# The order of the row transposes in an expert layer's block loop

### What is the reference?

```python
x = input_features.reshape(-1, Df)
aff = x @ centroids.T
assign = jnp.argmax(aff, axis=1)
order = jnp.argsort(assign)
xs = x[order]
...
for e in range(nE):
    h = _layernorm(xs, ln_g[e], ln_b[e])
    h = jax.nn.relu(h @ w1[e].T + b1[e])
    ye = xs + h @ w2[e].T + b2[e]
    y = y + jnp.where((es == e)[:, None], ye, 0.0)
out_sorted = alpha * y + (1.0 - alpha) * xs
```

### What was edited?

On TensorE, `turn_rows` of a block moves from directly in front of its own `up` to directly behind the `up` of the block before it, in front of a `down`. On ScalarE, `rows_out` moves with it: it now comes behind `hidden_out` of the block before. The loads, the buffers and the waits inside each helper are as they were.

```diff
                 turn_rows(0, 0)
                 up(0, 0)
+                turn_rows(0, 1)
                 turn_hidden(0, 0)
                 with pe.Fori(0, BLOCKS // 2 - 1) as i:
-                    turn_rows(i, 1)
                     up(i, 1)
+                    turn_rows(i + 1, 0)
                     down(i, 0)
                     turn_hidden(i, 1)
-                    turn_rows(i + 1, 0)
                     up(i + 1, 0)
+                    turn_rows(i + 1, 1)
                     down(i, 1)
                     turn_hidden(i + 1, 0)
-                turn_rows(BLOCKS // 2 - 1, 1)
                 up(BLOCKS // 2 - 1, 1)
...
                 rows_out(0, 0)
                 hidden_out(0, 0)
+                rows_out(0, 1)
                 with act.Fori(0, BLOCKS // 2 - 1) as i:
-                    rows_out(i, 1)
                     relu(i, 0)
                     hidden_out(i, 1)
                     rows_out(i + 1, 0)
                     relu(i, 1)
                     hidden_out(i + 1, 0)
-                rows_out(BLOCKS // 2 - 1, 1)
+                    rows_out(i + 1, 1)
                 relu(BLOCKS // 2 - 1, 0)
```

### What does the profiler show before the change?

How to read it: one execution, slowest core, us unless ns; L and a number is a source line. 1 busy time by engine, 2 the same in 40 slices (tenths; PEclk the granted TensorE clock), 3 DMA queues, 4 the chain that set the end, 5 groups by cost and what they waited for, 6 DMA issues and landing times. The chain is left out here.

```text
span 3322.2 us, 70395 instructions
## 1 busy us (share of the span) xinstructions
PE 2364.1 (71%) x29970; PEld 1488.5 (45%) x29971; DVE 1677.5 (50%) x2238; ACT 1244.0 (37%) x1744; POOL 378.3 (11%) x245
## 2 busy tenths in 40 slices
PE   5762177787567776088885796577777667776998
PEld 2321166676434334056553443365555533433443
DVE  4771722165735665311113434999889544765112
ACT  2662122255255654023331354233333234444332
POOL 1773000000001221300002100000000000222000
PEclk9885589798688988599997898665555578888999
DMA  3115055100010002400001233212110030000000
GB/s 124 76 76 153 11 116 124 68 1 1 26 45 1 0 1 104 166 24 28 28 28 48 85 145 132 56 46 69 45 45 18 19 121 29 0 0 0 13 13 25
DMA packets 200433, 175.24 MB, mean 53 GB/s; under 512 B 43120, under 2 KB 170688, under 8 KB 199648
## 3 DMA queue, kind: packets, MB, share of 16 engines
q1 hardware_dynamic: 197088, 162.79, 16.0%
q0 software_dynamic: 3072, 8.39, 0.8%
HBM read 101.90 MB, written 69.21 MB: 52 GB/s over the span
## 5 line engine op out<-in xcount | busy, mean ns | idle before, releaser
L1859 PE MATMUL moeC_ps_h<-moe_W,top_x_stream 128*128 x320 | 150.0, 612 | 44.4 <-ACT top_x_stream L1910 44.4
L399 PE MATMUL recB_ps_e<-recB_prod,recB_pick_head 128*32 128x224 f32 (+7 forms) x2048 | 128.2, 419 | 68.4 <-DVE recB_prod L625 66.4
L625 DVE TENSOR_TENSOR recB_prod<-recB_aq,recB_decayed 128x2048 f32<-128x2048 f32 (+14 forms) x120 | 163.6, 1363 | 16.1 <-DVE recB_decayed L619 0.5
L1958 DVE TENSOR_TENSOR top_x_stream<-moeC_ps_y,top_x_stream 128x256 f32<-128x256 f32 x40 | 17.0, 425 | 287.6 <-PE moeC_ps_y L1878 287.6
L1878 PE MATMUL moeC_ps_y<-moe_W,top_x_stream 128*128 x640 | 146.4, 382 | 2.6 <-ACT top_x_stream L1923 2.6
L1878 PEld LDWEIGHTS moeC_ps_y<-moe_W,top_x_stream 128*128 128x128 f32 x640 | 122.7, 192 | 36.5 <-issue 21.5
L450 PE MATMUL recB_ps_scan<-recB_R,recB_ZT 64*32 64x32 f32 x4096 | 101.9, 259 | 46.8 <-ACT recB_R L530 20.8
L399 PEld LDWEIGHTS recB_ps_e<-recB_prod,recB_pick_head 128*32 128x32 f32 x2048 | 76.7, 155 | 100.6 <-issue 83.1
L530 ACT ACTIVATE recB_R<-recB_ps_scan 64x512 f32<-64x512 f32 x128 | 69.8, 592 | 133.4 <-PE recB_ps_scan L437 133.4
L450 PEld LDWEIGHTS recB_ps_scan<-recB_R,recB_ZT 64*32 64x32 f32 x4096 | 91.6, 179 | 62.7 <-issue 51.3
L3110 PE MATMUL ffn_ps_h<-top_x_stream,later_w_fc 128*128 (+1 forms) x256 | 114.3, 605 | 5.0 <-ACTq L3141 5.0
(11 more groups left out here) (507 smaller groups left out, 5494.1 us busy)
## 6 DMA issues: line engine op xcount, KB each, us to landing
moe_W<-in_L_ffn_w SPq DMA_DIRECT2D x16, 1024.0 KB
sorted_in<-top_zeros SPq DMA_DIRECT2D x1, 5120.0 KB, 26.9
top_x_stream<-sorted_in SPq DMA_DIRECT2D x40, 128.0 KB, 2.0
sorted_out<-top_x_stream SPq DMA_DIRECT2D x40, 128.0 KB, 1.7
top_x_stream<-in_x SPq DMA_DIRECT2D x1, 4096.0 KB
del_vb<-delA_vb SPq DMA_DIRECT2D x8, 512.0 KB, 2.7
del_q<-delA_y_q SPq DMA_DIRECT2D x8, 512.0 KB, 3.5
del_k<-delA_y_k SPq DMA_DIRECT2D x8, 512.0 KB, 4.3
```

The source lines that it names most:

```text
L399: mm = nc.tensor.matmul(out[rows32(2 * odd + a)], pick_head[:, b, :], two[:, :, C2 * b + a, :, odd, 1:1 + CH - d], start=(b == 0), stop=(b ...
L625: nc.vector.tensor_tensor(out[:, :, :, 0:1 + L], both(aq_in[q][:])[:, :, :, d - 1:CH], decayed[:, :, 0:1 + L].unsqueeze(1).to_broadcast([P ...
L1859: mm = nc.tensor.matmul(ps_h[q][:, 512 * n:512 * n + 512], rowsT[:, q, c, :], W1[:, ds(e, 1), c, 512 * n:512 * n + 512].rearrange("p e f - ...
```

### What were the times without the change?

| what | value |
|---|---|
| time, median of 3 | 3331.58 us (3326.59 to 3332.76) |
| the profiled execution's own time | 3324.01 us |
| its span | 3322.2 us |
| mean granted clock, share of full | 0.802 |
| TensorE busy | 2364.1 us (71%) |
| VectorE busy | 1677.5 us (50%) |
| ScalarE busy | 1244.0 us (37%) |
| up products (L1859), busy | 150.0 us |
| down products (L1878), busy | 146.4 us |

### Faster or slower?

New time over old: 0.9868, so faster.

| what | before | after |
|---|---|---|
| time, median of 4 | 3330.72 us (3326.59 to 3332.76) | 3286.35 us (3277.83 to 3292.34) |
| ratio after to before | | 0.9868, 95% interval 0.9847 to 0.9889 |
| span of the profiled execution | 3322.2 us | 3285.5 us |
| first row turn to last output addition of the loop | 1410.1 to 1792.8: 382.7 us | 1407.3 to 1749.4: 342.1 us |

The kernel is 44.4 us faster in the medians. In the two traces the loop alone gives 382.7 - 342.1 = 40.6 us. (Every loop time here runs from the start of the first row turn to the start of the last addition to an output.)

A forecast was written before the change was run, and what follows sets the result against it. The prediction took TensorE to set the loop's pace, with one hole per block. From 3330.72 us it took 43 us less for the hole, gave back 1 us for late loads, and predicted 3290 us, range 3283 to 3300 us.

The forecast's parts named there:

- The write-back was the hole: Block loop on TensorE: up products idle 1.11 us per block, waiting for ScalarE to write the turned rows back.
- The term 39 x 1.11 us = 43 us: Block loop: the idle time before the up products goes in 39 of 40 blocks; two transposes (0.38 us) stay on the path.
- The term for late row loads, 1 us in all: Row turn in the loop: loads land about half a microsecond early; stalls in some blocks take back 1 us in all.
- Relu in time: Before the down products: Relu ends at 1609.62, ahead of 1610.7, so its wait stays hidden by about a microsecond.
- The clock: TensorE in the loop: almost without a break, yet the granted clock is expected to hold at 1.00.
- The route to a slower kernel: Granted clock 0.87 over a stage of about 344 us adds 51 us, giving about 3340 us; chance of slower 0.02.

### Why the direction and the time came out, and where the sum was wrong

The measured outcome is a kernel 44.4 us faster (3330.72 to 3286.35 us). Its main cause is that the up products no longer wait for ScalarE to write the turned rows back. The page's idle time ahead of them fell from 44.4 us to 1.2 us, and the block loop got 40.6 us shorter in the traces (382.7 to 342.1 us).

**The write-back was the hole: this held.** Doing the write-back twice in the kernel before made the loop 27.6 us longer, 0.70 us for each block, which is the distance between the two write-backs; doing it twice in the changed kernel left the loop at 342.3 us. With the row turn moved only half-way, behind the down products and ahead of the hidden turn, a wait of 0.23 to 0.33 us was left in place of 1.11 us, and the loop gained 32.9 us.

**The term 39 x 1.11 us = 43 us: too small.** The prediction took the idle time as the whole gain and left the two transposes on the path at 0.38 us. With nothing else in the way (the changed order with the row loads issued one output store earlier), a block takes 7.98 us in place of 9.35 us, which is 1.37 us less, and the loop gains 53.4 us. The other 0.26 us a block come from matmuls that now follow one another without a stop: 0.22 us from the row turn to the next products instead of 0.38 us and the idle time, and 3.43 us from the up products to what follows instead of 3.53 us. A shorter stop did not bring them: the kernel with the row turn half-way took 0.81 us of idle time out of each block, left a stop of 0.30 us, and gained 0.84 us a block, and from its up products to what follows it was still 3.53 us. The Trainium skill, "TensorE: Matmul & The Clock Gate", Part 2, says that weight loads may be pulled ahead of matmuls still in flight. The trace agrees: in the kernel with early loads the weights of the down products were loading at 1603.19 us, beside the row turn's matmuls (1603.08 to 1603.46) and before their own first matmul at 1603.30.

**The term for late row loads, 1 us in all: far too small, and it missed the mechanism.** The prediction compared the landing with the start of the turn, found half a microsecond to spare, and allowed for stalls of the turn itself. The turn was indeed on time, 3.44 us behind the start of the up products in short and long blocks alike. But the queue holds at the turn's wait, and the register load of the expert's number for the down products stands behind that wait. It started only when the rows had landed (1603.4 us in a long block), and the down products came 0.8 us after it, at 1604.21 us: 0.53 us late, in every second block. That took back 12.8 of the 53.4 us that the loop would have gained. Two experiments agree on the size: with the row loads issued earlier the loop took 329.3 us, and with the loads as they were but the register load in front of the wait it took 329.4 us, against 342.1 us with the change alone. The Trainium skill, "DMA: Bandwidth & Descriptors", "Latency and other measured facts", gives a `tensor_load` a floor of about 600 ns. This case's TENSOR_LOAD records show 0.30 us for the instruction, and some 0.8 us from its start to the products that use it; the measurement decides.

**The two errors have opposite signs.** 53.4 - 12.8 = 40.6 us, where the prediction had 43 - 1 = 42 us. The total was close because a gain of 10 us that was not seen and a loss of 12 us that was not seen nearly cancel; the sum does not deserve the trust that its result suggests.

**Relu in time: held.** The down products come sooner after the hidden turn, and the prediction found a microsecond to spare. In a block of the loop Relu ran from 1593.72 to 1594.78 us, 0.85 us before the down products at 1595.63. Only the last block's down products waited for Relu, 2.6 us, as they did in the kernel before. ScalarE's own idle time in front of Relu grew to 185.6 us, but it is off the path.

**The clock: held.** TensorE was busy for 196.09 us of a 200 us stretch of the loop, 176.71 us before, and the granted clock was 1.00 in both, its higher level. The stretch of full load in the last stage (100 of 100 us at 1.00) was a good guide. The route to a slower kernel did not open.

**What is left of the total.** The medians differ by 44.4 us and the loops by 40.6 us. Outside the loop the same code took 2939.5 us in the trace before and 2943.4 us in that after, and between 2944.6 and 2952.8 us in the traces of the five trial kernels. A few microseconds of any total are therefore not the loop's, and what moves them is not shown. The changed kernel with two write-backs is a case of it: 3294.6 us, with a loop that had not changed.

### What carries over to other kernels?

When an engine produces something that comes back to it through another engine, measure the whole latency of the round trip (here 1.49 us) and put that much other work between; part of the cover gives about that part of the gain, and the last tenths of a microsecond give more than their idle time. When a wait moves forward in a queue, look at everything behind it that needs a head start: register loads, not only the instruction that waits. A transfer that lands "just in time" for its own reader can still be late for the queue; moving either the load or the register read settles it.

### What did the runs show of the hardware that was not expected?

TensorE's queue can read its registers far ahead: with the row loads issued early, the number for the down products at 1603.30 us was fetched at 1598.8 us, 4.5 us before. Held at the wait for a row load, it loses that lead, and a register load of 0.30 us then costs about 0.5 us in every second block.

Idle time read from the trace understates what a removed stop gives: 1.11 us of idle time was worth 1.37 us, since the matmuls on either side of the stop also ran closer together once it was gone (0.16 and 0.10 us). A change of the stop's length alone did not touch that part: a second write-back made the stop 0.70 us longer and each block 0.70 us longer.
